# Mixture-of-experts block results: stored whole and gathered per token, in two block sets by batch

**Profiler page.** How to read it: one execution, slowest core, us unless ns; L and a number is a source line. 1 busy time by engine, 2 the same in 40 slices (tenths; PEclk the granted TensorE clock), 3 DMA queues, 4 the chain that set the end, 5 groups by cost and what they waited for, 6 DMA issues and landing times.

```text
span 318.4 us, 6426 instructions
## 1 busy us (share of the span) xinstructions
PE 243.6 (77%) x1418; PEld 186.7 (59%) x1418; DVE 199.6 (63%) x598; ACT 168.6 (53%) x675; POOL 184.0 (58%) x175
## 2 busy tenths in 40 slices
PE   7798899999999999868514277786886868687910
PEld 6344566666666665547403276685785768676810
DVE  6799998898999898965373056523332233233276
ACT  3533578888888787767511045344444353445400
POOL 3549812158688868662757645854555656445560
PEclk9999999999999999985555569979799797979785
DMA  7940000001111111110123232323422322228738
GB/s 209 304 124 2 1 0 2 2 17 36 36 36 35 37 33 33 37 51 8 59 49 96 67 86 73 89 80 98 113 79 77 82 78 78 67 79 280 229 87 255
DMA packets 32425, 25.49 MB, mean 80 GB/s; under 512 B 4334, under 2 KB 30192, under 8 KB 32390
## 3 DMA queue, kind: packets, MB, share of 16 engines
q1 hardware_dynamic: 23824, 14.52, 17.0%
q0 software_dynamic: 4320, 8.47, 8.1%
q10 hardware_dynamic: 4246, 2.10, 2.4%
HBM read 13.92 MB, written 11.61 MB: 80 GB/s over the span
## 4 chain that ended last, share of the span: by engine, by line
PE 55%; another core or an unknown queue 13%; DVE 13%; issue 10%; ACT 7%; DMA 1%; ACTq 1%; DVEq 0%
PE ps L971 13%; PE ps L1063 10%; PE ps L1074 8%; PE ps L939 5%; PE ps L1075 2%; PE ps L1056 2%; ACT hT L564 2%; PE ps L980 2%; DVE back L680 2%; PE ps L991 2%; DVE x_sb L921 2%; DVE back L671 2%; DVE x_sb L919 2%; PE ps L962 2%
## 5 line engine op out<-in xcount | busy, mean ns | idle before, releaser
L417 POOL DMA_INDIRECT returned<-y_sb,xt x71 | 72.3, 1018 | 55.7 <-DVE y_sb L881 33.7
L389 POOL DMA_INDIRECT dispatched<-rows,slot x64 | 66.3, 1036 | 42.2 <-issue 16.9
L881 DVE TENSOR_SCALAR y_sb<-ps,xt 128x128 f32<-128x128 f32 x71 | 24.8, 350 | 85.5 <-PE ps L1075 42.2
L1063 PE MATMUL ps<-xT,w_of 128*128 128x128 f32 x284 | 54.8, 322 | 30.5 <-ACT hT L564 24.0
L1063 PEld LDWEIGHTS ps<-xT,w_of 128*128 128x128 f32 x284 | 43.6, 220 | 35.8 <-issue 21.3
L971 PE MATMUL ps<-back,causal 128*128 128x512 f32 x128 | 61.9, 606 | 0.0
L556 ACT ACTIVATE xT<-ps 128x128 f32<-128x128 f32 x71 | 19.7, 278 | 78.7 <-PE ps L1056 42.4
L1074 PE MATMUL ps<-w_sb,hT 128*128 x284 | 49.6, 303 | 5.8 <-DVE y_sb L881 4.4
L1074 PEld LDWEIGHTS ps<-w_sb,hT 128*128 128x128 f32 x284 | 42.9, 216 | 8.3 <-issue 8.3
L564 ACT ACTIVATE hT<-ps,b_col 128x128 f32<-128x128 f32 x142 | 44.1, 369 | 1.1 <-PE ps L1063 0.6
L373 POOL TENSOR_TENSOR back<-qkv 128x1024 f32<-128x1024 f32 x16 | 31.4, 1965 | 20.5 <-ACT qkv L503 20.3
(11 more groups left out here) (171 smaller groups left out, 425.8 us busy)
## 6 DMA issues: line engine op xcount, KB each, us to landing
xt<-dispatched SPq DMA_DIRECT2D x71, 65.0 KB
back<-returned SPq DMA_DIRECT2D x7, 512.0 KB, 6.1
x_sb<-x SPq DMA_DIRECT2D x8, 256.0 KB, 5.2
out<-x_sb ACTq DMA_DIRECT2D x7, 256.0 KB, 2.5
returned<-y_sb,xt POOLq DMA_INDIRECT x71
w_sb<-w SPq DMA_DIRECT2D x1, 1024.0 KB, 5.7
w_sb<-w SPq DMA_DIRECT2D x2, 512.0 KB, 7.6
dispatched<-rows,slot POOLq DMA_INDIRECT x64
```

The lines of the kernel that those rows point to most:

```text
L389: pool.indirect_dma_start(out=dispatched[:, :], out_offset=bass.IndirectOffsetOnAxis(ap=slot[:, g * K + k:g * K + k + 1], axis=0), in_=row ...
L417: pool.indirect_dma_start(out=returned[:, :], out_offset=bass.IndirectOffsetOnAxis(ap=xt[:, n % G, D:D + 1].bitcast(I32), axis=0), in_=y_s ...
L1063: mm = pe.matmul(ps_h[n % 2][:, c * P:(c + 1) * P], w1_of[:, n % W, c * P:(c + 1) * P], xT[:, n % W, :], start=True, stop=True)
```

**Timings so far.**

| What | Value |
|---|---|
| median of 3 runs | 319.19 us |
| profiled execution, its own time | 320.1 us |
| its span | 318.4 us |
| mean granted TensorE clock | 0.877 |
| busy, TensorE / VectorE / ScalarE / GpSimd | 243.6 / 199.6 / 168.6 / 184.0 us |
| GpSimd scatters of results, 71 | 72.3 us |
| GpSimd scatters of tokens, 64 | 66.3 us |
| DMA bytes moved | 25.49 MB |

**Reference program.**

```python
x = x + attention(layernorm(x))                  # (QK^T * causal) V, no softmax, then wo
xm = layernorm(x).reshape(-1, D)                 # 4096 tokens
topk_p, topk_i = top_k(softmax(xm @ Wg), 2)
for e in range(8):
    ye = relu(xs @ W1[e] + b1[e]) @ W2[e] + b2[e]
    y += (expert == e) * ye
out[token] += y * topk_p                         # both of a token's results are added
x = x + out
```

**Change tried.** A block's 128 weighted rows are stored whole at the block's own place in a DRAM buffer, by SyncE, ten blocks behind the loads. When all blocks of a batch's range are stored, GpSimd gathers each tile's two rows per token from there straight into the tile used by the closing sums. This buffer is filled with zeros at the start. The blocks come in two sets in batch order: 48 for the first five batches and 31 for the last three, each set with regions and padding of its own, 79 blocks. The tables are computed with one block per partition and turned into a row by TensorE. Four of the eight batches' closing sums are done between blocks.

```diff
-    FIRST = (K * EARLY * L - E * (P - 1)) // P
-    FIRST -= FIRST % READ
-    REST = BLOCKS - FIRST
+    FIRST = (K * EARLY * L + E * (P - 1)) // P + 1
+    REST = (K * (B - EARLY) * L + E * (P - 1)) // P
+    BLOCKS = FIRST + REST
+    BEHIND = 10
+    CLOSING = [(b * T, T) for b in range(B - 1)] + [((B - 1) * T, T // 2), (N - 2, 1), (N - 1, 1)]
...
+            sp.wait_ge(zeros_done, 1)
+            for first in range(0, PAD_BLOCK + G * P, G * P):
+                sp.dma_start(results[first:first + G * P, :].rearrange("(p j) d -> p j d", j=G), y_sb[:, :, :]).then_inc(zeroed, 16)
...
-                wait(sp, return_done[n % G], 16 * (n // G))
+                wait(sp, y_done, n + 1 - G)
                 sp.dma_start(xt[:, n % G, :], dispatched[bass.ds(row_of[n], P), :]).then_inc(xt_in[n % G], 16)
...
-            for n in range(BLOCKS):
-                load_block(n)
-            for u, (g, tiles) in enumerate(CLOSING):
...
-                sp.dma_start(back[:, g * K * D:(g + tiles) * K * D].rearrange("p (t f) -> p t f", t=tiles),
-                             back_t[b][:, g % T:g % T + tiles, :]).then_inc(back_in[u], 16)
+            def store_block(n):
...
+                if n == 0:
+                    sp.wait_ge(zeroed, ZEROED)
+                sp.wait_ge(y_done, n + 1)
+                sp.dma_start(results[bass.ds(result_row[n], P), :], y_sb[:, n % G, :]).then_inc(results_in[batch_of(n)], 16)
+            pad_ends(0)
+            for n in range(BLOCKS + BEHIND):
+                if n < BLOCKS:
+                    load_block(n)
+                if n >= BEHIND:
+                    store_block(n - BEHIND)
...
-            def send_back(n):
-                wait(pool, y_done, n + 1)
+            def gather(g):
+                if g % T == 0:
+                    pool.wait_ge(results_in[g // T], 16 * blocks_of(g // T))
...
-                pool.indirect_dma_start(
-                    out=returned[:, :], out_offset=bass.IndirectOffsetOnAxis(ap=xt[:, n % G, D:D + 1].bitcast(I32), axis=0),
-                    in_=y_sb[:, n % G, :], in_offset=None,
-                    bounds_check=K * TOKENS - 1, oob_is_err=False).then_inc(return_done[n % G], 16)
+                for k in range(K):
+                    pool.indirect_dma_start(
+                        out=back[:, (g * K + k) * D:(g * K + k + 1) * D], out_offset=None, in_=results[:, :],
+                        in_offset=bass.IndirectOffsetOnAxis(ap=slot[:, g * K + k:g * K + k + 1], axis=0)).then_inc(back_in[unit], 16)
...
             def y_weighted(n):
                 wait(dve, y_mm, n + 1)
-                wait(dve, return_done[n % G], 16 * (n // G))
+                if n == 0:
+                    dve.wait_ge(zeroed, ZEROED)
+                if n >= G:
+                    dve.wait_ge(results_in[batch_of(n - G)], 16 * blocks_of(batch_of(n - G)))
...
             for k in range(-3, BLOCKS + 5):
                 block_step(block_stages, k)
                 rest_table(k)
+                if k in ADDED_AT:
+                    closing(ADDED_AT.index(k))
+            for u in range(len(ADDED_AT), len(CLOSING)):
+                closing(u)
```

More of the change, by code:

```diff
@@ L45, in preln_linear_attention_moe @@
     K = 2
-    ROW = D + 2
-    REGION = TOKENS + P
+    ROW = D + 1
+    EARLY = 5
+    OFFSET = EARLY * L + 2 * P
+    REGION = TOKENS + 4 * P
     PAD_BLOCK = E * REGION
-    NOWHERE = K * TOKENS
     G = 16
@@ L54, in preln_linear_attention_moe @@
     STATE_AFTER = 7
-    BLOCKS = (K * TOKENS + E * (P - 1)) // P
-    EARLY = 5
-    FIRST = (K * EARLY * L - E * (P - 1)) // P
-    FIRST -= FIRST % READ
-    REST = BLOCKS - FIRST
-    GROUPS = (B - 2, B - 1, B)
-    QE = len(GROUPS) * E
-    CLOSING = [(b * T, T) for b in range(B - 1)] + [((B - 1) * T + u, T // 2) for u in range(0, T, T // 2)]
+    FIRST = (K * EARLY * L + E * (P - 1)) // P + 1
+    REST = (K * (B - EARLY) * L + E * (P - 1)) // P
+    BLOCKS = FIRST + REST
+    SIZE = (FIRST, REST)
+    QE = (EARLY * E, (B - EARLY) * E)
+    BEHIND = 10
+    CLOSING = [(b * T, T) for b in range(B - 1)] + [((B - 1) * T, T // 2), (N - 2, 1), (N - 1, 1)]
     RING = 4
@@ L77, in preln_linear_attention_moe @@
         dispatched = nc.dram_tensor("dispatched", [PAD_BLOCK + P, ROW], F32, kind="Internal").ap()
-        returned = nc.dram_tensor("returned", [K * TOKENS, D], F32, kind="Internal").ap()
+        results = nc.dram_tensor("results", [PAD_BLOCK + G * P, D], F32, kind="Internal").ap()
         ident = sb("ident", [P, P])
@@ L86, in preln_linear_attention_moe @@
         expert_no = sb("expert_no", [P, E])
[L87 to L90, removed]
+        region_of = [sb(f"region_of{i}", [P, m]) for i, m in enumerate(QE)]
+        region_h = sb("region_h", [P, 2, E], BF16)
+        block_no = sb("block_no", [P, 1])
+        block_row = sb("block_row", [P, 1])
+        expert_step = sb("expert_step", [P, QE[0]])
+        one_row = sb("one_row", [P, QE[0]])
         padding = sb("padding", [P, ROW])
@@ L157, in preln_linear_attention_moe @@
[L157 to L163, removed]
@@ L164, in preln_linear_attention_moe @@
-        w1_at = [sb(f"w1_at{i}", [1, m], I32) for i, m in enumerate((FIRST, REST))]
-        b1_at = [sb(f"b1_at{i}", [1, m], I32) for i, m in enumerate((FIRST, REST))]
-        w2_at = [sb(f"w2_at{i}", [1, m], I32) for i, m in enumerate((FIRST, REST))]
+        end_row = sb("end_row", [1, 2, E], I32)
+        cnt_i = [sb(f"cnt_i{i}", [P, m], I32) for i, m in enumerate(QE)]
+        taken = [sb(f"taken{i}", [P, E + m]) for i, m in enumerate(QE)]
+        n_of = [sb(f"n_of{i}", [P, m]) for i, m in enumerate(QE)]
@@ new lines, in preln_linear_attention_moe @@
+        end_of = [sb(f"end_of{i}", [P, m]) for i, m in enumerate(QE)]
+        start_row = [sb(f"start_row{i}", [P, m + 1]) for i, m in enumerate(QE)]
+        jump = [sb(f"jump{i}", [P, m]) for i, m in enumerate(QE)]
+        steps_past = [sb(f"steps_past{i}", [P, m]) for i, m in enumerate(QE)]
+        rows_past = [sb(f"rows_past{i}", [P, m]) for i, m in enumerate(QE)]
+        expert_f = [sb(f"expert_f{i}", [P, 1]) for i in range(2)]
+        row_sum = [sb(f"row_sum{i}", [P, 1]) for i in range(2)]
@@ L168, in preln_linear_attention_moe @@
+        row_f = [sb(f"row_f{i}", [P, 1]) for i in range(2)]
+        row_at = [sb(f"row_at{i}", [1, m], I32) for i, m in enumerate(SIZE)]
+        result_at = [sb(f"result_at{i}", [1, m], I32) for i, m in enumerate(SIZE)]
+        w1_at = [sb(f"w1_at{i}", [1, m], I32) for i, m in enumerate(SIZE)]
+        b1_at = [sb(f"b1_at{i}", [1, m], I32) for i, m in enumerate(SIZE)]
+        w2_at = [sb(f"w2_at{i}", [1, m], I32) for i, m in enumerate(SIZE)]
         xt = sb("xt", [P, G, ROW])
@@ L191, in preln_linear_attention_moe @@
         ps_place = ps[:, 7, P:P + T * E].rearrange("p (t e) -> p t e", t=T)
-        ps_cnt = ps[0:1, 1, D + E:D + 2 * E]
-        ps_cnts = ps[0:1, 1, D + E:D + E + QE]
+        ps_cnt = [ps[:, 1, D + E:D + E + m] for m in QE]
+        ps_table = [ps[0:1, 6 + i, 0:2 * m].rearrange("p (two m) -> p two m", two=2) for i, m in enumerate(SIZE)]
         ps_qT_last = [ps[:, 0, 0:P], ps[:, 0, P:2 * P]]
@@ L231, in preln_linear_attention_moe @@
             sem("TX_done"), sem("xT_done"), sem("w1_done"), sem("h_mm"), sem("hT_done"), sem("y_mm"), sem("y_done"))
-        return_done = [sem(f"return_done{t}") for t in range(G)]
+        results_in = [sem(f"results_in{b}") for b in range(B)]
         back_in = [sem(f"back_in{u}") for u in range(len(CLOSING))]
@@ L241, in states, with batch_of, blocks_of @@
             return (T - 1) * (g // T) + g % T if g >= 0 else 0
-        def returns(t, n):
-            return (n - t - 1) // G + 1 if n > t else 0
         def blocks_until(b):
-            return min((K * (b + 1) * L + E * (P - 1)) // P, BLOCKS)
+            first = b < EARLY
+            return (0 if first else FIRST) + (K * (b + 1 - (0 if first else EARLY)) * L + E * (P - 1)) // P
+        def batch_of(n):
+            return next(b for b in range(B) if b == B - 1 or n < blocks_until(b))
+        def blocks_of(b):
+            return sum(1 for n in range(BLOCKS) if batch_of(n) == b)
         def batches(g):
@@ L282, in numbers, with reads @@
             part, at = (0, n) if n < FIRST else (1, n - FIRST)
-            last = min(at + READ, (FIRST, REST)[part])
-            return part, table[part][0:1, at:last]
+            return part, table[part][0:1, at:min(at + READ, SIZE[part])]
+        def reads(n):
+            return (n if n < FIRST else n - FIRST) % READ == 0
         @block.sync
@@ L302, in _, with pad_ends @@
             sp.dma_start(b2_bc[:, :], bcast(b2)).then_inc(b2_in, 16)
-            sp.wait_ge(consts, N_CONSTS)
             sp.wait_ge(fills, N_FILLS)
             sp.dma_start(dispatched[PAD_BLOCK:PAD_BLOCK + P, :], padding[:, :]).then_inc(pads_done, 16)
+            sp.wait_ge(zeros_done, 1)
+            for first in range(0, PAD_BLOCK + G * P, G * P):
```

(163 more changed lines are left out.)

106 lines of the change are left out of this document (23 added, 83 removed).

**Predicted.** The prediction took the block stage, 1.73 us per block mostly from engines handing blocks on, and the serial chain after it as the path: 319.2 + 13.8 + 5 - 8 = 330 us, range 314 to 344.

**Outcome.** New time over old: 1.141, so slower.

The changed kernel takes 364.46 us (median of 10 runs, 361.9 to 368.1) against 318.69 us for the kernel before (10 runs beside them): 1.141 times, 95% interval 1.136 to 1.146. It is slower by 46 us.

What follows compares the result with a forecast made beforehand.

Steps and rivals of the forecast that it cites:

- eight more blocks: Block stage: rounding up each expert's last block in the first set gives 79 blocks instead of 71, adding 13.8 us.
- the 1.73 us between two results: Block stage: the interval is mostly TensorE, ScalarE and VectorE handing a block on, which the change leaves alone.
- a credit of only 4 us for the scatters: SyncE's loads: it waited 20.3 us for scatters, but the last load was issued early, so only 4 us are saved.
- The direction: Whole kernel: slower by over 1%, chance 0.66; within 1%, 0.10; faster by over 1%, 0.24.
- Padding and tables: Pads and the rest's table move ahead or shrink, saving another 4 us.
- The end: After the last result: store, eight gathers, short sum and output take about 18 us against 13.5, so 5 us more.
- The zeroing: Start of the kernel: writing 20 MB of zeros takes 66 us, done well before the first result.
- The other outcome that was named: Block stage: if scatters' returns stretched the interval, blocks follow at 1.4 us, whole about 312 us; faster by over 1%: 0.24.

**Why the prediction was wrong in size, and right in direction by luck.**

The forecast was 330 us, 11 us more than before; measured were 364.46, 46 us more.

**The main cause.** The changed kernel puts 56 of its 64 gathers among the blocks, eight in a row, and while GpSimd issues them the other engines start late on one another's work. With all gathers moved behind the last result, the stretch from the first to the last block result fell from 157.9 to 109.9 us: the gathers among the blocks cost 48.0 us. With the same bytes loaded by SyncE in ten plain DMAs, a few blocks after each batch, the stretch took 112.3 us, so it is not the traffic. With the gathers spread to one per result it took 130.3 us, and the whole kernel 339.5 us instead of 364.5. That the lateness is the way from the gathers to the 48.0 us is read from the trace: VectorE, free and with its block's last matmul ended, started up to 7.7 us late in the changed kernel (the result at 295.31, whose matmul ended at 287.62), and at most 0.12 us late with the gathers last, its waits for stores aside.

**The account of the 45.8 us between the two spans.** Removing the old scatters gave 39.8 us (the kernel before took 120.8 us for this stretch, and 81.0 with the scatters left out). Against that stand the gathers with 48.0, SyncE's stores beside its loads with 20.8 (109.9 with, 89.1 without), and the eight more blocks, with the two sets and the new tables, 8.1. That is 37.1 us, the growth of the stretch; the later start adds 1.6 and the end 7.1. The parts were taken away one after another, most in a single run, so each holds for the kernel it was taken from. The runs without the old scatters and without the stores were on another chip, on which the kernel before took 321.8 and 323.7 us, about 1% longer.

**The step that failed.** The prediction read the 1.73 us between two results before as mostly TensorE, ScalarE and VectorE handing a block on, "which the change leaves alone". It saw that over a third of the time was waits for one another or for nothing named, and took them as part of that pace. Without indirect DMAs and stores among the blocks the engines need 1.14 to 1.16 us; the rest, some 0.57 us per block, was the scatters. The hint was in the profile: a scatter was priced by its own 983 ns on GpSimd, while a fifth of the chain of waits in that stretch stood under "another core or an unknown queue":

```profile
by line: PE ps L1063 25.1%; PE ps L1074 21.7%; another core or an unknown queue 20.4%; issue 9.5%; PE ps L1075 6.5%; PE ps L1056 5.8%; ACT hT L564 5.5%; DVE y_sb L881 2.6%; DVE w_of L876 1.2%; ACTq L564 0.9%; ACTq L272 0.6%; ACT xT L556 0.2
```

From the wrong reading came two wrong terms: a credit of only 4 us for the scatters where 39.8 were to be had, and no price at all for gathers among the blocks where they cost 48.0.

**The direction was luck.** The forecast put the loss on eight more blocks and a longer end. These cost 8.1 and 7.1 us, and with 1.6 for the later start they are less than the 39.8 us that the scatters gave back. What made the kernel slower are the gathers and the stores among the blocks, neither of which had a price.

**The eight more blocks** were put at 13.8 us and cost 8.1 with the two sets and the tables, for the same reason: a block's own pace is about 1.15 us, not 1.73.

**SyncE's stores** were not priced. Each load and each store takes SyncE about 0.5 us (a load at 227.72 and a store at 228.26 in the kernel with the gathers last), one after the other, so a block takes it some 1.06 us plus the table reads and the padding, about as much as TensorE needs. With no GpSimd issue in the way, a third of the chain was SyncE's; with the stores left out nearly all of it was TensorE's matmuls. Part of the 20.8 us lies in two long gaps, 13.5 us for two results that otherwise come 1.11 us apart: one behind eight padding transfers in a row (3.96 us) ahead of the second set's loads, one where VectorE waits 6.7 us for a batch's stores to land. With the stores left out the same padding leaves no such gap.

**Padding and tables**, credited with 4 us, gave nothing that the runs separate: they are inside the 8.1 us, and the first result came 1.6 us later and not earlier.

**The end** was right in its terms: a store, eight gathers in a row, the last landing, sums and output were put at 18 us and took 20.6. The output was too cheap: from the last one's issue at 358.99 to the end are 5.2 us, where 2.5 were put. In the trace after:

```profile
343.81 0.68 DVE L946 TENSOR_TENSOR x_sb<-x_sb,back 128x512 f32<-128x512 f32 x1
...
346.66 1.31 POOL L447 DMA_INDIRECT back<-results,slot  x1 [4.91 <-DMA results<-y_sb]
...
355.78 0.95 POOL L447 DMA_INDIRECT back<-results,slot  x1 [0.30 <-issue]
...
358.34 0.29 DVE L946 TENSOR_TENSOR x_sb<-x_sb,back 128x128 f32<-128x128 f32 x1 [1.91 <-DMA back<-results,slot]
```

The last result starts at 343.6, the first gather of the last batch at 346.66, the last at 355.78, and the last sum ends at about 359.0; the output follows to 364.2. The sums of the three batches before it lie beside the gathers, as forecast.

**The zeroing** was right to cost nothing: 20 MB, put at 66 us, went out between about 15 and 65 us, long before the first result at 185.7.

**The other outcome that was named**, about 312 us if the scatters' returns were what stretched the interval, had its premise half right: the scatters did stretch it, to 1.73 us from 1.16 (not the 1.4 that was put). But no load and no scatter's landing stands in the chain of the stretch before, shown above, so it was not through the loads' wait for the returns; and the gathers that replace the scatters do the same.

The Trainium skill, page "DMA: Bandwidth & Descriptors", section "SWDGE vs HWDGE vs iDMA", says that a DMA from GpSimd has its descriptors written by software into rings in SBUF, and that DMAs from SyncE and ScalarE never touch that path. No run here shows that path itself; what the runs show is that the same bytes cost 2.4 us of the stretch when SyncE loaded them and 48.0 when GpSimd gathered them. How the other engines come to start late meanwhile stays open. It was also not tried whether direct DMAs issued by GpSimd, or gathers of fewer bytes, do the same.

**What to carry to other kernels.**

An indirect DMA on GpSimd cost more here than its own busy time, as scatter and as gather: before moving one among latency-bound work, look at whether the other engines' waits under "remote" or "an unknown queue" fall into GpSimd's rows, and price it by the stretch with the rows left out. Swapping 71 scatters among the blocks for 56 gathers gained nothing (39.8 us given back, 48.0 paid). Spreading the gathers gave back 25 us; putting them all behind the blocks shortened the stretch by 48.0 us, but the whole kernel then took 384.0 us, so there it did not pay. An engine that only issues DMAs has a pace of its own as well: count its issues per block before giving it a second one, and look for bursts, like padding, that hold up what is queued behind them.

**What the runs showed of the hardware.**

- In GpSimd's rows of indirect DMAs, 0.95 us each with 0.30 us between them, SyncE's register steps ahead of stores took up to 0.7 us instead of 29 ns, VectorE started up to 7.7 us after both it and its block's last matmul were ready, and ScalarE 3.7 us late in the row shown. With no indirect DMA in the stage every MOVE ahead of a store took 29 ns, and from the second result on VectorE, its waits for stores aside, started within 0.5 us.
- The changed kernel, whose TensorE waited most, also got the lowest clock: the granted TensorE clock over the stage was 0.78, against 0.92 with the gathers last and 0.98 with the stores left out too (1.0 is 2.4 GHz, 0.5 is 1.2). TensorE was busy 111.4 us in the first and 97.0 us in the second for the same 772 recorded matmuls, so part of the 48.0 us is clock:

```profile
185.70:343.60 157.90, 111.42 (x772) 103.52 (x772) 48.97 (x176) 61.03 (x232) 53.36 (x56) 0.78 0.38 97
```

```profile
183.20:293.10 109.90, 96.97 (x772) 92.49 (x772) 44.16 (x167) 61.91 (x232) 0.00 (x0) 0.92 0.37 96
```

The columns are the stretch, its length, busy time and instructions of TensorE, its weight loads, VectorE, ScalarE and GpSimd, the granted clock, the DMA share and GB/s.
